# Step-size sums behind projections 3 and 4, the low half ahead of a root step, and one gate Silu moved to the middle of the group

**Trace summary.** One profiled execution on the slowest core, in us unless ns is written; L12 is line 12 of the kernel. 1 busy time (PEld: TensorE's weight loads), 2 busy tenths in 40 slices (PEclk: granted clock), 3 DMA queues, 4 the chain that ended last, 5 costly groups with the idle time before them and its releaser, 6 DMA issues.

```text
span 707.7 us, 11929 instructions
## 1 busy us (share of the span) xinstructions
PE 637.1 (90%) x3756; PEld 530.9 (75%) x3756; DVE 530.9 (75%) x1430; ACT 317.0 (45%) x577; POOL 296.3 (42%) x213
## 2 busy tenths in 40 slices
PE   0577999999998998898898989988889999999998
PEld 0566888988996975676666766665778989889887
DVE  4999869779986438596878869677889676586652
ACT  3454433524534434556655456553453534335322
POOL 5255573365634343333344243333035643643542
PEclk9999999999998998999999999999999999999999
DMA  9102000000000000000000000000000000000000
GB/s 341 74 1 69 0 1 1 0 0 0 2 1 1 1 0 1 1 1 0 1 0 0 0 0 0 0 0 1 1 1 1 2 31 0 19 11 0 30 0 31
DMA packets 6963, 11.06 MB, mean 16 GB/s; under 512 B 1040, under 2 KB 5904, under 8 KB 6544
## 3 DMA queue, kind: packets, MB, share of 16 engines
q1 hardware_dynamic: 6928, 10.63, 4.2%
HBM read 8.53 MB, written 2.10 MB: 15 GB/s over the span
## 4 chain that ended last, share of the span: by engine, by line
PE 67%; DVE 17%; issue 8%; ACT 5%; POOL 1%; SPq 1%; DVEq 0%; ACTq 0%; POOLq 0%
PE bank L1420 42%; PE bank L1566 16%; PE bank L1426 4%; PE bank L1720 3%; DVE work L802 2%; PE bank L1717 1%; DVE rs L427 1%; ACT work L1174 1%; DVE work L597 1%; DVE rs L434 1%; DVE work L585 1%; DVE stats L474 1%; SPq L354 1%; DVE equal L581 1%; DVE rs L424 1%
## 5 line engine op out<-in xcount | busy, mean ns | idle before, releaser
L1290 POOL TENSOR_TENSOR workr<-work,workr 128x512 fp32r<-128x512 f32 x64 | 99.1, 1549 | 173.3 <-ACT workr L990 173.3
L1420 PE MATMUL bank<-workr,wg 128*128 (+1 forms) x384 | 101.8, 401 | 3.4 <-DVE work L597 3.4
L1566 PEld LDWEIGHTS bank<-wd,workr 128*128 128x128 f32 x768 | 100.0, 191 | 5.1 <-POOL workr L1290 0.6
L1566 PE MATMUL bank<-wd,workr 128*128 128x256 f32 x768 | 102.7, 283 | 0.0
L1420 PE MATMUL bank<-workr,wu 128*128 (+1 forms) x384 | 99.0, 394 | 0.0
L1426 PE MATMUL bank<-cst,work 128*128 128x128 f32 (+1 forms) x368 | 57.9, 282 | 37.3 <-DVE work L479 24.9
L990 ACT ACTIVATE workr<-work 128x512 fp32r<-128x512 f32 x64 | 40.4, 631 | 107.2 <-PE bank L1566 54.8
L1420 PEld LDWEIGHTS bank<-workr,wu 128*128 128x128 f32 x384 | 73.5, 191 | 15.9
L1426 PEld LDWEIGHTS bank<-cst,work 128*128 128x128 f32 (+1 forms) x368 | 43.6, 146 | 53.7 <-issue 41.0
L1420 PEld LDWEIGHTS bank<-workr,wg 128*128 128x128 f32 x384 | 69.9, 193 | 15.9 <-DVE work L597 3.8
L597 DVE SCALAR_TENSOR_TENSOR work<-work,bank 128x512 f32<-128x512 f32 x64 | 43.7, 683 | 48.0 <-PE bank L1420 22.2
(11 more groups left out here) (151 smaller groups left out, 1159.0 us busy)
## 6 DMA issues: line engine op xcount, KB each, us to landing
x<-in_u SPq DMA_DIRECT2D x4, 512.0 KB, 6.5
out<-x SPq DMA_DIRECT2D x3, 512.0 KB, 3.0
work<-in_wu SPq DMA_DIRECT2D x1, 1024.0 KB, 5.6
work<-in_wg SPq DMA_DIRECT2D x1, 1024.0 KB, 7.6
work<-in_wd SPq DMA_DIRECT2D x1, 1024.0 KB, 11.6
work<-in_win SPq DMA_DIRECT2D x1, 640.0 KB, 3.6
work<-in_de SPq DMA_DIRECT2D x1, 512.0 KB, 10.8
work<-in_ue SPq DMA_DIRECT2D x1, 512.0 KB, 11.6
```

The source lines that it names most:

```text
L1290: gp.tensor_tensor(gus[:, LO, n % 2, :], gu[:, n % 2, :], gus[:, HI, n % 2, :].bitcast(fp32), ALU.subtract)\
L1420: last = nc.tensor.matmul(out, lhsT, rhs, start=n == 0, stop=n == len(pairs) - 1)
L1566: last = nc.tensor.matmul(o, lhsT, rhs, start=u % NU == 0 and m == 0 and g % 2 == 0, stop=u == NU - 1 and m == 2, skip_group_check=True)
```

**Timings so far.**

| what | before |
|---|---|
| median of 3 runs | 710.5 us (707.18 to 712.48) |
| the profiled execution: its time, and its span | 709.49 us, 707.7 us |
| PE busy | 637.1 us (90%) |
| DVE busy | 530.9 us (75%) |
| ACT busy | 317.0 us (45%) |
| POOL busy | 296.3 us (42%) |
| chain that ended last | PE 67%, DVE 17%, issue 8%, ACT 5% |
| mean granted TensorE clock | 0.983 of full speed |

**Task.**

```python
x = L0_attn_u                                    # (1, 2048, 256), fp32
x = x + 0.5 * ffn(layernorm(x))                  # dense 256->1024->256 and 512 routed experts
x = x + attn(layernorm(x))                       # state-space scan, below
x = x + 0.5 * ffn(layernorm(x))

def attn(u):                                     # 8 heads of 64, 64 states
    zxbcdt = u @ W_in.T
    z, xBC, dt = split(zxbcdt)                   # 512, 640, 8 columns
    xBC = silu(conv_b + causal_conv4(xBC, conv_w))
    x, B, C = split(xBC)                         # 512, 64, 64
    dt = softplus(dt + dt_bias)
    A = -exp(A_log)
    y = ssd_scan(x * dt, A * dt, B, C)           # uses exp of cumulative sums of A * dt
    y = rmsnorm((y + D_param * x) * silu(z)) * norm_w
    return y @ W_out.T
```

**Change tried.**

`sums` is issued after `project` 3 and 4 instead of before them. On VectorE, `lo_of` (the low half) follows `weights_of` at once, where one `norm()` stood between them; one `norm()` fewer is issued in that place, and the chain's later calls take up the step. On ScalarE, `gate(f, r, 0)`, the Silu of the next group's gate for its first tile, stands after `gate_copy_b(f, r, 0)`, where it stood after `gated_t(k + 1)`.

```diff
@@ VectorE, group @@
                     weights_of(k, 0)
-                    norm()
                     if front:
                         lo_of(f, r)
-                        norm()
+                    norm()
                     from_before(k, b, q, 0)
@@ ScalarE, group @@
                 if front:
                     gate_copy_b(f, r, 0)
+                    gate(f, r, 0)
                 if front:
                     conv_silu(f, r, 0)
                     conv_in(f, r, 1)
...
                 gated_t(k + 1)
                 if front:
-                    gate(f, r, 0)
                     conv_silu(f, r, 4)
                     chunk_decays(f, r)
                     exponents(k + 2, 0)
@@ TensorE, rest_of_front @@
-                sums(f, q)
                 project(f, q, 3)
                 project(f, q, 4)
+                sums(f, q)
```

**Effect.** Faster: a run takes 1.6% less time than it did.

| what | before | after |
|---|---|---|
| median | 709.15 us (707.18 to 712.48) | 698.56 us (696.85 to 699.52) |
| the profiled execution: its time, and its span | 709.49 us, 707.7 us | 697.88 us, 696.1 us |
| PE busy | 637.1 us (90%) | 633.8 us (91%) |
| DVE busy | 530.9 us (75%) | 522.7 us (75%) |
| mean granted TensorE clock | 0.983 | 0.988 |

The ratio of after to before is 0.9839, with a 95% interval of 0.9805 to 0.9873: about 11.4 us less (709.15 x 0.0161), at least 9.0 and at most 13.8; the two medians are 10.6 us apart. The prediction was 702.4 us, 8.1 us less than the 710.5 us that before had by its first three runs.

A forecast was written before the change was run, and what follows sets the result against it. The prediction took TensorE to bound nearly all of each group, with ScalarE and VectorE on the chain in tail and head; 7 x 0.55 + 6 x 0.7 = 8.1 us less gave about 702.4 us, range 698 to 707.

The forecast's parts named there:

- the gate's move: In the tail, the 0.52 us gate Silu holds back the last Silu; unmoved it stops the first gain; priced at nothing mid-group.
- the wait before the sums: After the output projection, TensorE waits for ScalarE to empty the shared bank; projection 3 can start about 1.2 us sooner.
- the tail: Group end: VectorE waits only 0.57 us before the last two convolutions, so convolution 4 ends some 0.55 us sooner, times 7.
- the head: Between weights and low half, removing the 1.00 us root step gains only TensorE's gap before the gate's matmuls: 0.7 us, times 6.
- the displaced root step: The root step lands later on VectorE at about 0.1 us a group, counted inside the range.

**Why the prediction was right about two of its steps, wrong about the gate, and too small in its sum.**

**The main cause.** The kernel became faster because TensorE no longer stops behind the output projection, and because the low half no longer waits for a root step. Between the two profiled executions the stretch behind the output projection became 6.75 us shorter over seven groups and the stretch around the low half 4.64 us over six, and 1.58 us came back. The sums moved alone took 703.32 us against 709.87, the low half moved alone 705.28, and both without the gate's move 697.41. With all three parts it took 698.56 us against 709.15.

**Right: the wait before the sums.** The prediction said that the sums wait for ScalarE to empty the bank that they share with the output projection, and that projections 3 and 4 stand behind the sums. With the sums behind them, projection 3 follows the output projection at once: it starts 1.6 us behind the output projection's start, where it was 3.2, so 1.6 us sooner for a forecast of 1.2. The tail of a group (from the output projection to the next group's transposes on TensorE) fell from 8.3 us to 7.74 or less.

**Wrong in size: the tail was priced at 0.55 us in all seven groups.** This is the step that failed. The seven are the first group, which is written out, and the six of the loop. The price came from one of them, in which VectorE waits 0.57 us before the last two convolutions. That wait is as long as VectorE is early, and VectorE is not equally early in all groups: before, it waited 0.42 to 0.57 us in five loop groups, 1.08 us in the first loop group and 3.06 us in the first group. These are the first group's lines:

```profile
281.51 0.69 DVE L847 TENSOR_TENSOR work<-work 128x512 f32<-128x512 f32 x1
285.26 2.95 DVE L802 SCALAR_TENSOR_TENSOR work<-bank,small,work 128x256 f32<-128x256 f32 x6 [3.06 <-ACT work L1139]
```

TensorE's timeline of that tail before, and behind it the same after:

```profile
280.48 1.95 PE L1420 MATMUL bank<-wo,work 128*128 128x256 f32 x8
282.99 0.81 PE L1420 MATMUL bank<-work,cst 128*128 128x16 f32 x6 [0.57 <-ACT work L1194]
283.65 1.70 PE L1420 MATMUL bank<-workr 128*128 128x260 f32 x12
...
288.81 0.66 PE L1426 MATMUL bank<-cst,work 128*128 128x128 f32 x4 [1.30 <-ACT work L1146]
```

```profile
278.61 1.95 PE L1419 MATMUL bank<-wo,work 128*128 128x256 f32 x8
280.20 1.78 PE L1419 MATMUL bank<-workr 128*128 128x260 f32 x12
...
285.46 0.65 PE L1425 MATMUL bank<-cst,work 128*128 128x128 f32 x4 [0.70 <-ACT work L1145]
```

The first group's tail went from 8.33 to 6.85 us, 1.48 less. Of the six loop groups' tails, the first, third and fifth went to 7.14 us (1.16 or 1.17 less) and the others to between 7.64 and 7.74 (0.58 to 0.60 less). Together the tails gave 1.48 + 3.49 + 1.78 = 6.75 us, where the prediction had 3.9. With the sums moved alone they gave 5.66: the first group 1.48, the first loop group 1.16, and the other five 0.51 to 0.67. So the price held in five groups and was less than half of the gain in two.

**Right: the head.** The prediction gave the root step's removal not its own 1.00 us but TensorE's gap before the next gate's matmuls, 0.7 us. The heads (from those transposes to the gate's matmuls) went from 5.2 to 4.42 us, 0.77 us less as a mean of six: 4.64 us for a forecast of 4.2.

**Too small: what is given back.** The prediction left 0.1 us a group for the displaced root step. That step cost TensorE nothing that shows: in the second loop group it took 17.07 us from the gate's matmuls to the output projection before and 17.06 after. But in two loop groups (the third and the fifth) 0.79 us came back, as a collision of VectorE with GpSimd (its lines are in the last section) that before had fallen outside TensorE's path. It comes with the move of the low half: with that move alone the same two groups have it, with the sums moved alone they don't. So the loop's sum is 5.27 + 4.64 - 1.58 = 8.33 us; measured from the Exp table load on ScalarE ahead of the loop's groups to the one behind them were 8.31.

The large tail gains of these two groups belong to the same collision. TensorE reaches its output projection 0.79 us later there, so that VectorE is early again. In the third loop group VectorE waited 0.42 us for ScalarE ahead of the last two convolutions before, and 1.08 us with the low half moved alone, where the collision is and the sums are not moved. What the two tails gained over the 0.51 and 0.53 us of the sums alone, 1.29 us together, is most of the 1.58 lost just ahead of them. Net of the collision the tails gave 6.75 - 1.58 = 5.17 us.

**Wrong, and without consequence: the gate's move.** The prediction said that the gate Silu, left in the tail, would stop the sums' gain, and so that its move was needed. It read from the chain that the gate ended just when the last convolution did. That tie is no bound: when the sums move, the Silu and the copy ahead of the gate become early together with the convolutions, and the gate still fits in between. Putting it back changed the six loop groups by 0.01 us; moving it alone gave 0.08 us of 709.87. The step had no term of its own in the sum, so this error did not move the forecast.

**Probably not from the change: the granted clock.** The tails and heads explain 8.3 us in the loop and 1.5 in the first group, 9.8 in all, within the interval's 9.0 to 13.8. In the profiled pair the first group gained 1.6 us more. TensorE idles there for 1.9 us, and behind it the granted clock falls, in stretches of differing length. Windows of before (us, busy us of PE, PEld, DVE, ACT and POOL with instruction counts, PEclk, DMA):

```profile
265.00:270.00 5.00, 3.10 (x14) 1.71 (x14) 4.96 (x31) 3.17 (x6) 2.08 (x2) 1.00 0.01 2
270.00:275.00 5.00, 5.00 (x13) 1.75 (x13) 4.96 (x19) 1.89 (x5) 1.03 (x1) 0.57 0.01 3
275.00:280.00 5.00, 5.00 (x36) 5.00 (x35) 3.03 (x11) 2.12 (x5) 0.47 (x1) 0.75 0.00 0
```

The same windows with the gate alone moved:

```profile
265.00:270.00 5.00, 3.11 (x13) 1.66 (x12) 4.96 (x31) 3.02 (x6) 2.08 (x2) 0.97 0.00 2
270.00:275.00 5.00, 5.00 (x19) 2.84 (x18) 4.96 (x21) 2.78 (x6) 1.06 (x1) 0.69 0.02 3
275.00:280.00 5.00, 5.00 (x43) 4.92 (x41) 3.77 (x11) 2.12 (x5) 1.56 (x1) 1.00 0.00 0
```

In windows of 1 us the clock stood at 0.50 (1.2 of 2.4 GHz) from 271 to 277 us before, and from 270 to 273 us with the gate alone moved. TensorE's list is the same in these two kernels. Yet the first group without its tail took 31.11 us in one and 29.49 in the other, 29.50 with the whole change, and 27.94 with the sums and the low half moved and the gate left, where the clock stayed at 1.00. These are single executions, and what one of them gains here another stretch can take: that last kernel took 1.45 us longer than before ahead of the first group. The 18 runs of before alone differ by 5.5 us, at mean granted clocks of 0.976 to 0.988. So I take the 1.6 us of the profiled pair's 11.6 for a matter of one execution and not of the change; one trace of each kernel can't settle it. That the medians hold such a share too was not shown; the interval leaves room for it.

**What to carry to other kernels.**

A gain that ends where another engine becomes the bound has a different size in each repetition: read the wait at that engine in every group, the first and the odd ones too, before multiplying one group's number. Two pieces of work that end together on a chain do not both bound it; ask which of them starts earlier once the change has moved what lies ahead. An instruction that must wait until a shared bank is emptied should not be issued ahead of work that does not need that bank. And gains of neighbouring stretches have to be added up together: here a tail looked better by 0.6 us because the stretch ahead of it had just lost 0.79.

**What the runs showed of the hardware.**

In these traces a VectorE operation that reads both its operands from on-chip buffers (L847, from `work`) does not run beside a GpSimd operation that reads such buffers: the one that starts later takes longer, and the profile books the wait as duration, not as idle time. Timelines of GpSimd and VectorE after, first in the fifth loop group, then in the fourth:

```profile
418.82 1.04 POOL L1389 TENSOR_TENSOR state<-state,work 64x512 f32<-64x512 f32 x1 [3.85 <-PE bank L1419]
418.85 1.55 DVE L847 TENSOR_TENSOR work<-work 128x512 f32<-128x512 f32 x1
```

```profile
389.59 1.49 POOL L1389 TENSOR_TENSOR state<-state,work 64x512 f32<-64x512 f32 x1 [3.98 <-PE bank L1419]
389.49 0.69 DVE L847 TENSOR_TENSOR work<-work 128x512 f32<-128x512 f32 x1
```

Where GpSimd started 0.03 us earlier, the gating took 1.55 us in place of 0.69, ended 0.54 us behind GpSimd's operation (418.82 + 1.04 = 419.86, then to 420.40), and TensorE waited 0.72 us for it. Where VectorE started 0.10 us earlier, GpSimd's operation took 1.49 us in place of 1.04, which cost TensorE nothing. With the low half moved alone, the gating of the third and the fifth loop group started 0.03 us behind GpSimd's operation too, took 1.55 us, and TensorE waited 0.72 us for it. The Trainium skill's "SBUF — State Buffer", in "SBUF: two separate sides", says that VectorE (in a 2-port perf mode, or with two SBUF inputs against a GpSimd operation that reads SBUF) and GpSimd share a port pair, that the one which starts first holds it for its whole instruction, and that the other blocks; these lines agree.

The root step that the change took off the chain had been in the same wait before:

```profile
414.83 1.59 POOL L1380 TENSOR_TENSOR work<-work 128x512 f32<-128x512 f32 x1 [5.06 <-ACT work L1181]
...
415.43 1.01 DVE L427 TENSOR_SCALAR rs<-rs 128x2 int32<-128x2 int32 x1
416.36 0.68 DVE L812 TENSOR_TENSOR workr<-bank,workr 128x512 fp32r<-128x512 f32 x1
```

GpSimd's operation ended at 416.42 us and the 128x2 step at 416.44. After the change the low half goes first, and the step behind it still ends with GpSimd's operation (405.67 + 1.59 = 407.26, and 406.88 + 0.40 = 407.28):

```profile
405.67 1.59 POOL L1379 TENSOR_TENSOR work<-work 128x512 f32<-128x512 f32 x1 [4.41 <-ACT work L1180]
```

The low half, which reads one operand from a bank, took 0.68 us in both kernels, after the change wholly beside that GpSimd operation. So what the change took off the chain was a wait for GpSimd that the low half itself does not share. Two 128x2 root steps at 404.1 us after the change, with GpSimd idle, took 0.16 us each; where such a step costs 1 us in these timelines it is mostly a wait, and its neighbour on GpSimd shows for what.
